# The reworked end of the hyperbolic stage, and mixture stages with a later zero fill, halved norms and a split wait for weights

## The edit

- Norms are worked out in two halves, split into `variances` (up to the root) and `inverses` (from the root). The half of the first batch is made while the stage before still runs, the other among the first tiles of the stage that uses it.
- Mixture: the zero fill of `tl` waits for four normalized tiles; the projection waits for `wc` alone, whose load no longer waits for a memset, and the load of `ra` follows it.
- Hyperbolic stage: results come back in four halves into other buffers and earlier; squares, sums, factors and scaling are on VectorE, in place of ScalarE and GpSimd; ten projection tiles stand ahead of the last head's products, with their copies on VectorE; the last exponential is cut in two; the last head has a sum, a root and a scaling of its own.

```diff
     def load(self, sp):
+        sp.dma_start(self.wc[:, :, :], self.w_cat.rearrange("(c p) n -> p c n", p=P)).then_inc(self.loaded, 16)
+
+        sp.wait_ge(self.loaded, 16)
         sp.wait_ge(self.zeroed, 1)
-        sp.dma_start(self.wc[:, :, :], self.w_cat.rearrange("(c p) n -> p c n", p=P)).then_inc(self.loaded, 16)
         sp.dma_start(self.ra[0:E * R + 1, :], self.right_aug).then_inc(self.loaded, 16)
...
-    def moments(self, dve, a, z, part=0):
-
+    def span(self, part):
+        return (part * NT // 2, (part + 1) * NT // 2) if self.halves else (0, NT)
+
+    def variances(self, dve, part=0):
+
+        a, z = self.span(part)
         nc, tmp, stats = self.nc, self.env.lnt, self.env.stats
...
+    def inverses(self, dve, part=0):
+
+        a, z = self.span(part)
         dve.wait_ge(self.std_done, part + 1)
-        nc.vector.reciprocal(self.env.rstd[:, a:z], tmp[:, 1, a:z]).then_inc(self.step, 1)
-        dve.wait_ge(self.step, n0 + 8)
-
-    def roots(self, act, a, z, part=0):
+        self.nc.vector.reciprocal(self.env.rstd[:, a:z], self.env.lnt[:, 1, a:z]).then_inc(self.step, 1)
+        dve.wait_ge(self.step, (part + 1) * self.STEPS)
+
+    def roots(self, act, part=0):
         tmp = self.env.lnt
+        a, z = self.span(part)
         act.wait_ge(self.step, part * self.STEPS + 7)
...
                 pool.memset(rank[:, j:j + 1], float(E - j)).then_inc(rank_done, 1)
 
+            pool.wait_ge(xn_done, 4)
             pool.memset(tl[:, :, ER:RA], 1.0).then_inc(ones_done, 1)
             pool.memset(tl[:, :, RA:P], 0.0).then_inc(ones_done, 1)
 
         @block.vector
         def _(dve):
-            norm.moments(dve, 0, NT)
...
                 base(t)
+                if t == 2:
+                    norm.variances(dve, 1)
+                if t == 8:
+                    norm.inverses(dve, 1)
                 if t + 4 < NT:
                     normalize(t + 4)
...
                     after.sums(2 * n + 1)
+                    if n == NQ + 1:
+                        after.variances(dve, 0)
+                    if n == NQ + 3:
+                        after.inverses(dve, 0)
             dve.wait_ge(x_added, 2 * NQ)
...
-            norm.roots(act, 0, NT)
-            nc.scalar.preload_act_table_set("exp_and_others")
...
                 if t + 2 < NT:
                     transposed(t + 2)
+                if t == 4:
+                    norm.roots(act, 1)
+                    nc.scalar.preload_act_table_set("exp_and_others")
...
                 nc.scalar.activation(tlT[:, q % 2, :], ps_tlT(q), ACT.Copy).then_inc(tlT_copied, 1)
+                if after is not None and q == NQ // 2 + 1:
+                    after.roots(act, 0)
...
-            pe.wait_ge(experts.loaded, 32)
...
+            pe.wait_ge(experts.loaded, 16)
             for t in range(NT):
...
+            pe.wait_ge(experts.loaded, 32)
             left(0)
...
                 if b + 1 < BATCH:
                     body(crossing, b, PAIRS - 1, 0)
+
+                    after.variances(dve, 0)
+                    after.inverses(dve, 0)
                 else:
                     body(plain, b, PAIRS - 1, None)
...
                 if b + 1 < BATCH:
                     body(crossing, b, PAIRS - 1, 0)
+                    after.roots(act, 0)
                 else:
...
+EARLY, AHEAD_OF_LAST = 8, 10
...
+        o_half = [[ra_rep[:, 0, :], stack_f[:, :]], [ra_rep[:, 1, :], tiles[:, 4, :]]]
+        out_tok = [tiles[:, s:s + 2, :].rearrange("p s n -> p (s n)").rearrange("p (t d) -> p t d", d=D) for s in (0, 2)]
+        osq = [x_ring[:, 2 + i, :] for i in range(2)]
+        ons = v_aug[:, 0, :, :].rearrange("p t d -> p (t d)")
+        oT = aug[:, :, :, :].rearrange("p a t d -> p (a t d)")[:, 0:2 * D].rearrange("p (j n) -> p j n", j=2)
+        wo_sb = qk_raw[:, 0:KC * D].rearrange("p (c n) -> p c n", c=KC)
...
         def weights_to(c):
-            return [c < z for _, z in root_batches].index(True) + 1
+
+            return [c < z for _, z in root_batches].index(True) + 1 + (c >= CHUNKS - WIDE)
...
-        def scale_out(engine, b):
-            f = ons[b][:, 1, :].rearrange("p (h t) -> p h t", h=HB).unsqueeze(3).to_broadcast([P, HB, TB, DB])
-            return engine.tensor_tensor(out_tok[b].rearrange("p t (h d) -> p h t d", d=DB),
-                                        o_all[b].rearrange("p (h t d) -> p h t d", h=HB, d=DB), f, ALU.mult)
+        def scale_out(engine, b, half, h, n):
+
+            h0 = half * HB // 2 + h
+            f = ons[:, b * NF + h0 * TB:b * NF + (h0 + n) * TB].rearrange("p (h t) -> p h t", h=n).unsqueeze(3)
+            return engine.tensor_tensor(out_tok[b].rearrange("p t (h d) -> p h t d", d=DB)[:, h0:h0 + n, :, :],
+                                        o_half[b][half][:, h * ROW_K:(h + n) * ROW_K].rearrange("p (h t d) -> p h t d", h=n, d=DB),
+                                        f.to_broadcast([P, n, TB, DB]), ALU.mult)
...
+
+            HH = HB // 2 * ROW_K
+            sp.wait_ge(S["scores_read"], (HEADS - 1) * 2 * NCHK)
+            sp.wait_ge(S["grpT_done"], HEADS * 4)
+            sp.wait_ge(S["o_stored"], (HEADS - 2) * 16)
+            for half in range(2):
+                sp.dma_start(o_half[0][half], o_scratch[:, half * HH:(half + 1) * HH]).then_inc(S["o_loaded0"], 16)
+            sp.wait_ge(S["pool_step"], HEADS * PREP)
+            sp.dma_start(wo_sb, w_o.rearrange("(c p) n -> p c n", p=P)).then_inc(S["w_loaded"], 16)
             store_o(HEADS - 2)
 
-            for b in range(BATCH):
-                n = HB if b + 1 < BATCH else HB - 1
-                for s in (O_TILES[b], O_TILES[b] + 1):
-                    sp.wait_ge(*summed(last_in(A_SLOTS, s)))
-                sp.wait_ge(S["o_stored"], (b * HB + n) * 16)
-                sp.dma_start(o_all[b][:, 0:n * ROW_K], o_scratch[:, b * HB * ROW_K:(b * HB + n) * ROW_K]
-                             ).then_inc(S[f"o_loaded{b}"], 16)
-            sp.wait_ge(S["av_done"], av(CHUNKS))
-            sp.dma_start(wo_sb, w_o.rearrange("(c p) n -> p c n", p=P)).then_inc(S["w_loaded"], 16)
-            sp.wait_ge(S["x_saved"], 64)
-            for q in range(4):
+            sp.wait_ge(S["scores_read"], HEADS * 2 * NCHK)
+            sp.wait_ge(S["o_stored"], (HEADS - 1) * 16)
+            sp.dma_start(o_half[1][0], o_scratch[:, 2 * HH:3 * HH]).then_inc(S["o_loaded1"], 16)
+
+            def load_back(q):
                 ts = slice(q * NT // 4, (q + 1) * NT // 4)
                 sp.dma_start(env.X[:, ts, :], xs[:, ts, :]).then_inc(x_back[q], 16)
+
+            sp.wait_ge(*summed(last_in(A_SLOTS, 4)))
+            sp.dma_start(o_half[1][1][:, 0:HH - ROW_K], o_scratch[:, 3 * HH:4 * HH - ROW_K]).then_inc(S["o_loaded2"], 16)
+            sp.wait_ge(S["x_saved"], 64)
+            sp.wait_ge(S["av_done"], av(CHUNKS - 8))
+
+            sp.wait_ge(*summed(CHUNKS - 1))
+            for q in range(2):
+                load_back(q)
+            sp.wait_ge(S["osum_done"], 4)
+            for q in range(2, 4):
+                load_back(q)
...
-            pool.wait_ge(S["o_ready"], 1)
-            scale_out(nc.gpsimd, 1).then_inc(S["o_scaled1"], 1)
...
-            norm.moments(dve, 0, NT)
...
             for n in range(8):
                 normalize(n)
+                if n == 3:
+                    norm.variances(dve, 1)
...
+                if n == 4:
+                    norm.inverses(dve, 1)
...
+            def o_sums(b, half, h, n, to):
+
+                a = b * NF + (half * HB // 2 + h) * TB
+                src = o_half[b][half][:, h * ROW_K:(h + n) * ROW_K]
+                link(nc.vector.tensor_tensor(to, src, src, ALU.mult))
+                nc.vector.reduce_sum(ons[:, a:a + n * TB], to.rearrange("p (n d) -> p n d", d=DB), AX.X
+                                     ).then_inc(S["osum_done"], 1)
+
+            def o_scales(a, z):
+                f = ons[:, a:z]
+                link(nc.vector.tensor_scalar(f, f, col(SC), 1e-30, ALU.mult, ALU.max))
+                link(nc.vector.reciprocal(f, f))
+                link(nc.vector.tensor_scalar(f, f, col(XMAX), 1.0, ALU.mult, ALU.min))
+
+            def result_copied(t):
+
+                dve.wait_ge(S["loT_done"], t + 1)
+                if t >= 2:
+                    dve.wait_ge(S["out_done"], t - 1)
+                nc.vector.tensor_copy(oT[:, t % 2, :], bank(t % 2, 0, D)).then_inc(S["loT_copied0"], 1)
+
+            def tile(t):
+                if t + 1 < AHEAD_OF_LAST:
+                    result_copied(t + 1)
                 dve.wait_ge(S["out_done"], t + 1)
                 dve.wait_ge(x_back[t * 4 // NT], 16)
                 xt = env.X[:, t, :]
                 nc.vector.tensor_tensor(xt, bank(2 + t % 2, 0, D), xt, ALU.add).then_inc(S["x_added"], 1)
                 dve.wait_ge(S["x_added"], t + 1)
                 after.sums(t)
+                if t == TB + 2:
+                    after.variances(dve, 0)
+                if t == TB + 6:
```

(136 more changed lines are left out.)

## What the kernel has to compute

```python
x = x + attn_a(layernorm(x), Wq, Wk, Wv, Wo, bo)
x = x + ffn(layernorm(x), W_lin, b_lin, gate_w, left, right)
x = x + attn_b(layernorm(x), W_q, W_k, W_v, W_o, log_c, beta, attention_bias)
x = x + ffn(layernorm(x), W_lin, b_lin, gate_w, left, right)

def ffn(x):                                   # 8 experts of rank 4, two chosen for each token
    weights, idx = top_k(softmax(x @ gate_w.T), 2)
    t = einsum('nd,nkdr->nkr', x, left[idx])
    return x @ W_lin.T + b_lin + sum(weights * einsum('nkr,nkro->nko', t, right[idx]))

def attn_b(x):                                # 16 heads of 16
    q_h, k_h, v_h = (exp_map_at_origin(split_heads(x @ W.T), c) for W in (W_q, W_k, W_v))
    weights = softmax(-beta * poincare_distance(q_h, k_h, c), axis=-1)      # by arccosh
    out_tan = einsum('bhst,bhtd->bhsd', weights, log_map_at_origin(v_h, c))
    out_heads_tan = log_map_at_origin(exp_map_at_origin(out_tan, c), c)
    return concat(out_heads_tan) @ W_o.T
```

## Where the time went without the edit

| | us |
|---|---|
| median of 3 runs | 5734.27 |
| lowest and highest | 5729.20, 5734.58 |
| the profiled execution's own time | 5730.4 |
| its span | 5728.3 |
| VectorE busy (share) | 4707.3 (82%) |
| ScalarE busy | 4469.5 (78%) |
| TensorE busy | 4099.9 (72%) |
| GpSimd busy | 1430.8 (25%) |

### Profiler output for the unedited kernel

The page is one execution under the profiler, slowest core; times in us unless marked ns, Lnnn a source line. Parts: engine busy times, 40 slices in busy tenths (PEclk is TensorE's granted clock), DMA queues, the critical chain, the costliest instruction groups (busy, mean ns, idle before and its releaser), DMA issues. The chain is left out here.

```text
span 5728.3 us, 68965 instructions
## 1 busy us (share of the span) xinstructions
PE 4099.9 (72%) x22020; PEld 1827.5 (32%) x22020; DVE 4707.3 (82%) x7137; ACT 4469.5 (78%) x3424; POOL 1430.8 (25%) x1258
## 2 busy tenths in 40 slices
PE   8999999999999999855555555555555555555547
PEld 4555555555555555521111111111111111111105
DVE  7666666766666666699999999999999999999966
ACT  4555555555555555579999999999999999999993
POOL 0000000000000000034444444444444444444320
PEclk9999999999999999967667766776667666776668
DMA  1000000000000000189999999999999999989881
GB/s 40 5 5 6 5 5 5 5 5 5 5 5 5 5 5 2 64 199 189 194 190 194 189 194 190 191 195 188 197 186 198 186 198 186 198 186 198 184 190 63
DMA packets 149376, 639.48 MB, mean 112 GB/s; under 512 B 32662, under 2 KB 74840, under 8 KB 79064
## 3 DMA queue, kind: packets, MB, share of 16 engines
q0 software_dynamic: 73728, 536.90, 46.8%
q1 hardware_dynamic: 75224, 97.37, 5.2%
HBM read 70.22 MB, written 27.13 MB: 17 GB/s over the span
## 5 line engine op out<-in xcount | busy, mean ns | idle before, releaser
L1502 DVE SCALAR_TENSOR_TENSOR b_tiles<-b_ra_rep,b_cap,psum 128x1024 f32<-128x1024 f32 x1024 | 1261.8, 1273 | 55.3 <-PE psum L1768 53.4
L1768 PE MATMUL psum<-b_qT,b_kT 126*128 126x512 bf16 x2048 | 811.5, 507 | 673.2 <-DVE b_tiles L1502 670.1
L679 DVE CUSTOM_DVE_ANT_0 a_srow<-psum,a_bias 128x512 f32<-128x512 f32 (+3 forms) x1280 | 725.7, 607 | 494.1 <-PE psum L860 491.0
L738 ACT ACTIVATE a_pT<-psum 128x512 f32<-128x512 f32 (+3 forms) x1056 | 511.9, 527 | 657.2 <-PE psum L872 656.9
L1781 PE MATMUL psum<-b_tiles,b_v_aug 128*32 128x512 f32 x2752 | 523.9, 847 | 488.7 <-ACT b_tiles L1682 488.7
L1509 DVE TENSOR_SCALAR b_tiles<-b_tiles 128x2048 f32<-128x2048 f32 x512 | 762.3, 1489 | 4.6
L872 PE MATMUL psum<-ident,a_srow 128*128 128x128 f32 x4352 | 625.6, 280 | 70.6 <-DVE a_pT L551 32.9
L756 ACT ACTIVATE a_srow<-a_srow,a_nmax 128x1536 f32<-128x1536 f32 (+15 forms) x512 | 610.4, 1197 | 23.1 <-DVE a_nmax L685 21.2
L860 PE MATMUL psum<-a_k,a_q 64*128 64x512 f32 (+3 forms) x2560 | 623.5, 572 | 0.0
L1682 ACT ACTIVATE b_tiles<-b_tiles,b_sc 128x8192 f32<-128x8192 f32 (+1 forms) x87 | 620.9, 7137 | 2.9
L1768 PEld LDWEIGHTS psum<-b_qT,b_kT 126*128 126x128 bf16 x2048 | 156.7, 110 | 1458.1 <-DVE b_tiles L1502 1093.7
(11 more groups left out here) (222 smaller groups left out, 5262.4 us busy)
## 6 DMA issues: line engine op xcount, KB each, us to landing
b_tiles<-b_tiles POOLq DMA_DIRECT2D x344, 1024.0 KB, 13.1
X<-b_tiles POOLq DMA_DIRECT2D x168, 1024.0 KB, 13.0
b_ra_rep<-ra_scratch SPq DMA_DIRECT2D x32, 1024.0 KB, 10.2
row_scratch<-b_tiles SPq DMA_DIRECT2D x6, 2048.0 KB, 16.2
b_qk_raw<-row_scratch SPq DMA_DIRECT2D x31, 304.0 KB, 2.9
b_v_raw<-row_scratch SPq DMA_DIRECT2D x31, 136.0 KB, 8.6
X<-in_x_dram SPq DMA_DIRECT2D x8, 512.0 KB, 6.5
a_wqk<-in_wqk_dram SPq DMA_DIRECT2D x32, 128.0 KB, 2.7
```

What stands on the lines that cost most here:

```text
L679: nc.vector.tensor_tensor_reduce(out=srow[:, n % ROWS, h, a:z], in0=bank(c % 2 * 2 + h, 0, z - a), in1=bias[:, h, off + a:off + z], scale= ...
L1502: nc.vector.scalar_tensor_tensor(out=a[:, s * HALF:(s + 1) * HALF], in0=ra_rep[:, j, s * HALF:(s + 1) * HALF], scalar=cap[:, j, k:k + 1], ...
L1768: last = nc.tensor.matmul(half_ps(s)[:, i * BANK:(i + 1) * BANK], kT[:, j, k * P:(k + 1) * P], qT[:, j, cs], start=True, stop=True)
```

## Expected

The prediction took the serial end of the hyperbolic stage, from the last accumulating transfer to the last projection tile, as what the change acts on. 5734 less 20 there plus 1 net elsewhere gave about 5715 us, range 5704 to 5726.

## Measured

New time over old: 0.9951, so close to no change.

| | us |
|---|---|
| before, median of 5 runs (lowest, highest) | 5729.32 (5728.53, 5734.58) |
| changed, median of 5 runs (lowest, highest) | 5703.74 (5701.08, 5707.62) |
| ratio, changed to before | 0.9951, 95% interval 0.9938 to 0.9964 |
| the changed kernel's profiled execution, and its span | 5701.68, 5699.8 |

What follows compares the result with a forecast made beforehand.

Steps and rivals of the forecast that it cites:

- The step that failed: Hyperbolic end: weights last to 5588; early tiles (about 1.35 us each), second batch's scaling and last products to 5606.
- the tiles behind it: Hyperbolic end: last head to 5613, then twenty tiles at 1.1 us, variances among them, to about 5636.
- the end: End of the hyperbolic stage: filling VectorE's idle hole and shortening the serial chain gains about 20 us.
- That ten early tiles fill the hole: Hyperbolic end: ten of 32 projection tiles run before the last head's products, in VectorE's 57.02 us idle hole.
- The earlier reload of the second batch's results: Hyperbolic end: reload no longer competes with the last accumulations, so the last logarithm comes near 5573.5.
- The seams between stages: Mixture stages and first attention: earlier starts against time given back, net about +1 us.
- the second mixture's first addition: Start of the second mixture: can come about 2.5 us sooner, as its weights still have to land.
- table load: Both mixtures: ScalarE's two table loads among the tiles give back about 1.5 us in each.
- The first mixture's first addition: Start of the first mixture: can come about 4 us sooner.
- Its VectorE-bound end: End of the first mixture, bound by VectorE: 1.7 us given back.
- The middle of the first attention: Middle of the first attention, where sqrt and exp tables alternate: 2.5 us given back.
- The strongest way to a slower kernel: Hyperbolic end: root waits for slowed reloads, tiles and products stall on cold TensorE; 28 us back, 5743 us; slower 0.04.

## Afterwards

### Why the prediction was wrong

The main cause: in the kernel before, squares, sums, factors and scaling of the heads finished long before stood behind the last head's products, between their copy and the first projection tile, while VectorE had sat idle for 57.02 us ahead of that copy. The change works them off in that wait. The stretch from copy to first tile was 20.41 us before. With the early work and all projection tiles behind the last head it is 2.54. With only the factors and scalings moved back behind the products, in the same order, the kernel took 12.6 us more (5715.43 against 5702.87), and the first tile came 10.9 us later from the mark. In that run the stretch took 13.46 us; the other 6.95 of the 20.41 go with the squares and sums, which stayed early and were not moved back by themselves. The whole new end on the norms and mixtures of before gave 23.3 us by the medians and 27.2 from its mark, of 25.6 for the whole change.

**The forecast, 5715 us with a range of 5704 to 5726, missed the 5703.74 us at its edge, by gaining too little.** It forecast 19 us off 5734.27; 25.6 off 5729.32 were measured. Of the 11.3 us by which the time missed, 5 are the starting value, the median of three runs, which lay that far above the later median of before; the other 6.3 are gain that was not forecast. From 5729.32 the same gain would have given 5710, with the result inside a range as wide; the mechanism's error is in the 6.3.

**The step that failed is a term of the sum: 18 us from the end of the weights, at 5588, to the last products' end, at 5606.** Ten early tiles of 1.35 us and a scaling of 4.43 come to 17.9, so all of them seem to have been counted behind the weights. It measured 11.0 us (5590.09 to the copy at 5601.06). Eight early tiles did take 9.5 us from the first addition to the eighth, 1.35 each, but the first came at 5581.62, and seven of the ten were added while ScalarE still worked on the weights. The factors had been worked out in the wait for the last accumulations, and half of the products of the cut exponential ran behind the eighth tile.

Part of the 7 us was taken back: the weights ended 69.4 us after the mark, where 5588 would have been 66.1. From the mark, the copy came 3.7 us sooner than forecast, and the tiles behind it took 29.2 us where 30 were forecast. So the end gained 24.0 us from its mark where about 20 were forecast.

**Cutting the last exponential in two was given no term of its own.** With all tiles behind the last head the copy follows the weights by 2.6 us; with the one uncut exponential of before it followed by 6.45 (5594.09 to 5600.54). So the cut is worth about 4 us in that order. That is read from the traces and was not run by itself.

**That ten early tiles fill the hole was not what brought the gain.** They did run there, as forecast. Without them the kernel took 5702.87 us, which can't be told from 5703.74. In the traces of these two they save 9.2 us behind the last head's copy and push that copy back by 8.3, since TensorE takes the last products only after tiles 7 and 9, counted from 0, and between them waits 2.13 us for VectorE, which is scaling the second batch. The granted clock had a part in that: it fell from 1.00 to 0.50 over the last products, which took 3.46 us, and over two tiles behind them. With the new end on the norms of before it stayed at 1.00, the products took 1.92 us, and the last tile came 4.0 us sooner than without early tiles. So by these three traces the early tiles are worth 0.8 us in one execution and 4.0 in another, and nothing that a median shows.

**The earlier reload of the second batch's results was right as a mechanism, about half the size forecast, and idle in this order.** The last logarithm was forecast near 5573.5, 6.3 us earlier; it started at 5575.52, 3.1 us earlier than before when measured from the mark. With the reload cut by seven eighths, which leaves most of that batch's results out of the output, it started another 4.7 us earlier, and the last tile not at all: the row of sums, factors and tiles on VectorE and TensorE's order set the end. Only with all tiles behind the last head did 4.1 of those 4.7 us reach its copy.

**The seams between stages: a net loss of 1 was forecast, and the traces show a gain.** The halved norms, the later zero fill and the split wait alone, on the end of before, took 3.9 us less than before, with an interval from 9.7 less to 1.1 more, so the sign is open by the runs. By the traces, the second mixture's first addition follows the stage before it 3.3 us sooner (2.5 forecast), and no table load takes that back (1.5 forecast for two): there is only one, and it costs nothing that shows. The first mixture's first addition comes 4.2 us sooner after the attention's last sums (2287.28 to 2296.91 before, 2288.80 to 2294.21 changed; 4 forecast). Its two table loads cost 2.0 us between the second and the ninth addition (8.54 before, 10.51 changed; 1.5 forecast), but the second addition had come 1.2 us sooner still, at the full clock (four matmuls in 1.16 us in place of 2.18), so that only 0.8 are given back in all. Its VectorE-bound end gives back 1.65 (1.7 forecast). The hyperbolic stage's first projected result then comes 1.0 us sooner, which was not forecast. The middle of the first attention cost 1.1, not 2.5.

**The zero fill.** In the second mixture of before, two tiny operations took 2.70 and 2.61 us side by side while GpSimd ran a memset of 2.63 us; in the changed kernel they take 0.17 (half as wide, with no memset beside them). The Trainium skill, "SBUF — State Buffer", section "SBUF: two separate sides", says that VectorE in some modes and GpSimd lock a shared port pair for a whole instruction. The trace agrees: VectorE's first operation of 2.70 us ends at 5659.90, 0.04 after the memset. The width is not the cause: at the start of the hyperbolic stage of before, the same operation beside a memset of 0.95 us took 0.45 us, and ended 0.04 after that memset too (2366.94 and 2366.90). The delay of the fill alone was not run.

**The strongest way to a slower kernel**, a new root held up by reloads and tiles stalled on a cold TensorE, did not come. The root ended at 5569.34, 6.2 us before the last accumulation landed. Stalls of the second kind are there, but small: two of the changed kernel's tiles behind the last head took 1.85 and 1.73 us for four matmuls in place of 1.03, and with the slower last products that is about 3 us in all.

### What to carry to other kernels

Count what stands serially between the last result that must be waited for and the first operation of the next train, and move what does not need that result into the wait in front of it: here that was worth more than everything else. Before filling the same hole with work from behind it, ask what the engine's program order then does to the late result; in the changed kernel's trace ten tiles saved 9.2 us behind it and delayed it by 8.3. When several stretches of a short end are changed, measure each from a mark inside the same execution, since whole runs of one kernel (up to 8.7 us apart) cannot resolve them, and look at the granted clock there before a difference of a few us is put down to the code.

### What the runs showed of the hardware

- Accumulating transfers slow down beside plain reloads. Cutting a reload from 1920 KB to 256 KB moved the landing of the last of four 1024 KB accumulations forward by 4.7 us (the logarithm that waits for it, from 54.86 to 50.20 after the mark).
- TensorE's granted clock after a short idle is not the same from one execution to the next. With a wait of 1.9 us behind small work, it stayed at 1.00 in one kernel and fell to 0.56 over the next 3 us in another, which runs the same instructions there. Behind a wait of 2.13 us it stayed at 1.00 with the new end alone and fell to 0.50 in the changed kernel (sixteen matmuls in 1.92 and 3.46 us). The Trainium skill, "TensorE: Matmul & The Clock Gate", Part 1, says that the number of slow matmuls varies between runs of the same kernel. The traces here are of like kernels and not of one kernel twice, and go the same way.
- Two table loads around a root in the first mixture took 2.91 us in all (2299.68 to 2302.59), 1.28 each, with the root of 0.31 between them. TensorE then waited 1.45 us for ScalarE, which is only two tiles ahead there.
- A VectorE operation of 128x32 elements beside a GpSimd memset ended 0.03 to 0.04 us after the memset in three places of the kernel before: 2.45 us beside 2.63, 0.45 beside 0.95, and 2.70 beside 2.63. The same operation on half the width, with no memset beside it, took 0.17.
